# Output products of an attention in three passes of the round format, heads in turn

### What does this kernel compute?

```
heads, dim_head = (16, 64)                       # b=2, latents 1024 rows, context 77 rows, D=256
q = ln_lat @ Wq
kv = jnp.concatenate([xn, ln_lat], axis=1) @ Wkv
weight = einsum('bhld,bhnd->bhln', q * scale, k * scale)      # masked
weight = softmax(weight, axis=-1)
out = einsum('bhln,bhnd->bhld', weight, v)
out = out.transpose(0, 2, 1, 3).reshape(b, l, heads * dim_head)
return out @ Wout                                # (b, 1024, 1024) @ (1024, 256)
```

### Which lines change?

The output products, before in f32 (`o_raw` by `wop`), are made from two fp32r parts of each operand: high by high, low by high, high by low, accumulated in PSUM. ScalarE's copies now write the high parts, rounded to fp32r; VectorE makes the low parts. The two heads' products are issued in turn, in two banks, and both banks are reported ready at the end; "cmax" is issued in turn as well. The first product with the values of a unit now waits for VectorE's low part.

```diff
-        wop = al.sb("wop", [P, D])
+        wop_h = al.sb("wop_h", [P, D], F32R)
+        wop_l = al.sb("wop_l", [P, D], F32R)
...
-        o_raw = al.sb("o_raw", [P, TB])
+        o_h = al.sb("o_h", [P, TB], F32R)
+        o_l = al.sb("o_l", [P, TB], F32R)
... ScalarE
-                                nc.scalar.activation(wop[:, :].unsqueeze(1), wo[:, ds(p, 1), :], ACT.Copy).then_inc(wop_done, 1)
+                                act.wait_ge(wop_low, p)
+                                nc.scalar.activation(wop_h[:, :].unsqueeze(1), wo[:, ds(p, 1), :], ACT.Copy).then_inc(wop_done, 1)
...
-                    nc.scalar.activation(o_raw[:, :], po[:, :], ACT.Copy).then_inc(o_copied, 1)
+                    nc.scalar.activation(o_h[:, :], po[:, :], ACT.Copy).then_inc(o_copied, 1)
... VectorE
+            def low_outputs(units):
+                dve.wait_ge(o_copied, units + 1)
+                nc.vector.tensor_tensor(o_l[:, :], po[:, :], f32(o_h[:, :]), ALU.subtract).then_inc(o_low, 1)
...
                 for j in range(UNITS):
                     u = p * UNITS + j
                     was = (j - 1) % UNITS
+                    low_outputs(u)
                     for kind, i in orders[j]:
...
+                        if j == 1 and (kind, i) == ("max", 5):
+                            dve.wait_ge(wop_done, p + 1)
+                            nc.vector.tensor_tensor(wop_l[:, :].unsqueeze(1), wo[:, ds(p, 1), :],
+                                                    f32(wop_h[:, :]).unsqueeze(1), ALU.subtract).then_inc(wop_low, 1)
... TensorE
-                elif kind == "cmax":
-                    rows = rows_of[i]
-                    for tile in range(4):
-                        last = pe.matmul(bank[:, tile * CP:(tile + 1) * CP],
-                                         qh[unit % 2][rows, tile * P:(tile + 1) * P], kh[kslot][rows, S:S + CP],
-                                         start=(tile == 0), stop=True, skip_group_check=True)
...
-                elif kind == "out":
-                    pe.wait_ge(o_copied, units + 1)
-                    rows = rows_of[i % 2]
-                    for tile in range(2):
-                        local = 2 * (i // 2) + tile
-                        last = pe.matmul(bank[:, tile * D:(tile + 1) * D], o_raw[rows, local * P:(local + 1) * P],
-                                         wop[rows, :], start=(tile == 0), stop=True, skip_group_check=True)
+            def head_pair(kind, i, slots, unit, kslot, units):
+                if kind == "cmax":
+                    for tile in range(4):
+                        for h in range(2):
+                            last = pe.matmul(side[slots[h]][:, tile * CP:(tile + 1) * CP],
+                                             qh[unit % 2][rows_of[h], tile * P:(tile + 1) * P],
+                                             kh[kslot][rows_of[h], S:S + CP],
+                                             start=(tile == 0), stop=True, skip_group_check=True)
+                            if tile == 3:
+                                last.then_inc(side_ready, 1)
+                else:
+                    pe.wait_ge(o_low, units + 1)
+                    for tile in range(2):
+                        local = i + tile
+                        for m, (o, w) in enumerate(((o_h, wop_h), (o_l, wop_h), (o_h, wop_l))):
+                            for h in range(2):
+                                last = pe.matmul(side[slots[h]][:, tile * D:(tile + 1) * D],
+                                                 o[rows_of[h], local * P:(local + 1) * P], w[rows_of[h], :],
+                                                 start=(tile == 0 and m == 0), stop=(m == 2), skip_group_check=True)
+                                if tile == 1 and m == 2:
+                                    last.then_inc(side_ready, 1)
...
                             if i == 0:
-                                pe.wait_ge(o_copied, u + 1)
+                                pe.wait_ge(o_low, u + 1)
```

More of the change, by code:

```diff
@@ L514, in attention_phase @@
         wop_done = al.sem("wop_done")
+        wop_low = al.sem("wop_low")
+        o_low = al.sem("o_low")
         mask_in = al.sem("mask_in")
@@ L584, in _ @@
                 nc.gpsimd.memset(f32(qm[s][:, :]), 0.0).then_inc(qm_zero, 1)
-            nc.gpsimd.memset(wop[:, :], 0.0)
+            nc.gpsimd.memset(f32(wop_h[:, :]), 0.0)
+            nc.gpsimd.memset(f32(wop_l[:, :]), 0.0)
             nc.gpsimd.memset(acc[1][:, :, :], 1.0)
@@ L681, in _ @@
             nc.vector.memset(keep[:, :, :], 0.0)
-            nc.vector.memset(o_raw[:, :], 0.0).then_inc(init_dve, 1)
+            nc.vector.memset(po[:, :], 0.0)
+            nc.vector.memset(f32(o_h[:, :]), 0.0)
+            nc.vector.memset(f32(o_l[:, :]), 0.0).then_inc(init_dve, 1)
             dve.wait_ge(mask_in, 32)
@@ L767, in _ @@
                         n += 1
+                        if j == 1 and (kind, i) == ("max", 5):
+                            dve.wait_ge(wop_done, p + 1)
+                            nc.vector.tensor_tensor(wop_l[:, :].unsqueeze(1), wo[:, ds(p, 1), :],
+                                                    f32(wop_h[:, :]).unsqueeze(1), ALU.subtract).then_inc(wop_low, 1)
             end = PAIRS * JOBS + PRO
+            low_outputs(PAIRS * UNITS)
             job("sum", 0, end, 0, None, None, None)
@@ L824, in job @@
                         last = pe.transpose(bank[:, t * P:(t + 1) * P], o_sum[:, t * P:(t + 1) * P], ident[:, :])
-                elif kind == "out":
-                    pe.wait_ge(o_copied, units + 1)
-                    rows = rows_of[i % 2]
-                    for tile in range(2):
-                        local = 2 * (i // 2) + tile
-                        last = pe.matmul(bank[:, tile * D:(tile + 1) * D], o_raw[rows, local * P:(local + 1) * P],
-                                         wop[rows, :], start=(tile == 0), stop=True, skip_group_check=True)
-                return last
+                return last
+            def head_pair(kind, i, slots, unit, kslot, units):
[10 more added lines that the diff above has]
+                    pe.wait_ge(o_low, units + 1)
+                    for tile in range(2):
+                        local = i + tile
[6 more added lines that the diff above has]
+                                    last.then_inc(side_ready, 1)
             def scores(j, t):
@@ L862, in _ @@
                     pe.wait_ge(side_done, PRO_SPLITS - 1)
+                if kind == "cmax":
+                    if i == 0:
+                        head_pair(kind, 0, (n % SIDE_BANKS, (n + 1) % SIDE_BANKS), 0, 0, None)
+                    continue
                 job(kind, i, n % SIDE_BANKS, i if kind == "q" else 0, 0, None, 1).then_inc(side_ready, 1)
@@ L884, in side_job @@
                     def side_job(kind, i, n):
+                        together = kind in ("cmax", "out")
+                        if together and i % 2:
+                            return
                         bank_free(n)
@@ L910, in side_job @@
                             if j == 1:
-                                pe.wait_ge(wop_done, p + 1)
-                        job(kind, i, n % SIDE_BANKS, unit, kslot, pslot, units).then_inc(side_ready, 1)
+                                pe.wait_ge(wop_low, p + 1)
+                        if together:
+                            head_pair(kind, i, (n % SIDE_BANKS, (n + 1) % SIDE_BANKS), unit, kslot, units)
+                        else:
+                            job(kind, i, n % SIDE_BANKS, unit, kslot, pslot, units).then_inc(side_ready, 1)
                     pe.wait_ge(row_in, u * 32 + 32)
@@ L932, in _ @@
             job("inv", 0, 1, 0, None, None, end + 1).then_inc(side_ready, 1)
[L933 to L936, removed]
+            for i in (0, 2):
+                pe.wait_ge(side_done, end + i + 1)
+                head_pair("out", i, ((2 + i) % SIDE_BANKS, (3 + i) % SIDE_BANKS), 0, None, PAIRS * UNITS)
 E = 8
```

### Where does the old version spend its time?

How to read it: one execution, slowest core, us unless ns; L and a number is a source line. 1 busy time by engine, 2 the same in 40 slices (tenths; PEclk the granted TensorE clock), 3 DMA queues, 4 the chain that set the end, 5 groups by cost and what they waited for, 6 DMA issues and landing times. The chain is left out here.

```text
span 1555.0 us, 24542 instructions
## 1 busy us (share of the span) xinstructions
PE 1337.9 (86%) x8338; PEld 827.9 (53%) x8349; DVE 973.9 (63%) x1751; ACT 677.1 (44%) x897; POOL 709.1 (46%) x323
## 2 busy tenths in 40 slices
PE   5969999999999999999999999979997767579208
PEld 4745545555555555555555555547665555468108
DVE  5266565566656655556556656563787698565984
ACT  5224344344443443444444434335554443347754
POOL 3416666667577576676676666632001322101000
PEclk9979999999999999999999999979998788889659
DMA  5420000000000000000000000032002000000001
GB/s 202 176 60 1 16 15 0 15 15 0 15 15 0 15 15 2 13 15 15 0 15 15 0 15 0 0 107 75 1 1 95 1 1 1 1 1 0 0 1 55
DMA packets 38113, 38.34 MB, mean 25 GB/s; under 512 B 2606, under 2 KB 34714, under 8 KB 38068
## 3 DMA queue, kind: packets, MB, share of 16 engines
q1 hardware_dynamic: 38068, 37.75, 7.4%
HBM read 26.49 MB, written 11.12 MB: 24 GB/s over the span
## 5 line engine op out<-in xcount | busy, mean ns | idle before, releaser
L607 POOL TENSOR_TENSOR att_acc<-att_acc,att_probs 128x1024 f32<-128x1024 f32 (+1 forms) x224 | 531.3, 2372 | 89.9 <-ACT att_probs L655 55.0
L711 DVE TENSOR_REDUCE att_mx<-att_side 128x1 f32<-128x512 f32 x528 | 338.9, 686 | 83.3 <-PE att_side L801 82.1
L655 ACT ACTIVATE att_probs<-att_sc 128x1024 f32<-128x1024 f32 x256 | 261.7, 1025 | 193.3 <-PE att_sc L842 185.1
L850 PE MATMUL att_po<-att_probs,att_v 128*64 128x512 f32 (+1 forms) x1152 | 268.4, 601 | 0.0
L602 POOL TENSOR_TENSOR att_acc<-att_probs 128x1024 f32<-128x1024 f32 x32 | 76.3, 2385 | 236.1 <-ACT att_probs L655 236.1
L850 PEld LDWEIGHTS att_po<-att_probs,att_v 128*64 128x64 f32 (+1 forms) x1152 | 74.1, 136 | 141.3 <-issue 130.9
L737 DVE SCALAR_TENSOR_TENSOR res_x<-att_side,att_o_inv,res_x 128x256 f32<-128x256 f32 x264 | 115.6, 479 | 35.4 <-PE att_side L830 25.1
L842 PE MATMUL att_sc<-att_qh,att_kh 64*128 64x512 f32 (+1 forms) x576 | 126.1, 433 | 5.1 <-ACT att_probs L655 3.3
L801 PE MATMUL att_side<-att_kh,att_qh 64*128 64x512 f32 x528 | 122.7, 461 | 6.5 <-DVE att_mx L711 5.4
L842 PE MATMUL att_sc<-att_qh,att_kl 64*128 64x512 f32 (+1 forms) x576 | 115.0, 394 | 0.0
L842 PE MATMUL att_sc<-att_qm,att_onesr 64*128 64x512 f32 (+1 forms) x576 | 114.1, 390 | 0.0
(11 more groups left out here) (314 smaller groups left out, 2421.1 us busy)
## 6 DMA issues: line engine op xcount, KB each, us to landing
v_scratch<-val_vs SPq DMA_DIRECT2D x16, 512.0 KB
att_v<-v_scratch SPq DMA_DIRECT2D x16, 512.0 KB
moe_raw<-w_upT SPq DMA_DIRECT2D x2, 1408.0 KB
res_x<-x SPq DMA_DIRECT2D x4, 512.0 KB, 6.6
moe_raw<-w_downT SPq DMA_DIRECT2D x2, 1024.0 KB, 6.3
out<-res_x SPq DMA_DIRECT2D x4, 512.0 KB, 2.9
att_qm<-att_maxrow SPq DMA_DIRECT2D x66, 2.0 KB
wv_raw<-L_xattn_Wkv SPq DMA_DIRECT2D x1, 1024.0 KB
```

What stands on the lines that cost most here:

```text
L607: nc.gpsimd.tensor_tensor(a[0:rows, :, :], a[0:rows, :, :], slot[0:rows, :, :], ALU.add).then_inc(acc_done, 1)
L655: nc.scalar.activation(dst, src, ACT.Exp).then_inc(exp_done, 1)
L711: nc.vector.tensor_reduce(mx[:, 4 * head + tile, half:half + 1], bank[:, :], AX.X, ALU.max).then_inc(side_done, 1)
L850: last = pe.matmul(po[rows_of[h], :], v[j // 2][0:rows, t, rows_of[h]], pr[0:rows, h, :], start=(t == 0), stop=(t == NKT - 1), skip_group_ ...
```

### How fast was the old version?

| | before |
|---|---|
| median of 3 runs | 1550.94 us (1549.66 to 1556.2) |
| the profiled execution | 1556.73 us, span 1555.0 us |
| TensorE products (PE) busy | 1337.9 us, 86% |
| VectorE (DVE) busy | 973.9 us, 63% |
| ScalarE (ACT) busy | 677.1 us, 44% |
| GpSimd (POOL) busy | 709.1 us, 46% |
| granted TensorE clock from 590 to 646 us | 1.00 |

### What was predicted before the run?

The prediction took the first attention's 32 units, run in sequence on TensorE with the next unit's maxima paced by VectorE, as the bound. 8 us less and 11 to 15 more than 1550.94 us, partly hidden in waits, gave 1554 us (1543 to 1564).

### Did it help?

Run time went up by 1.0%.

| | before | after |
|---|---|---|
| median | 1551.28 us (6 runs, 1549.39 to 1557.12) | 1567.17 us (6 runs, 1566.11 to 1571.79) |
| ratio | | 1.0105, 95% interval 1.0082 to 1.0128 |
| the profiled execution | 1556.73 us, span 1555.0 us | 1571.79 us, span 1570.0 us |
| busy PE / DVE | 1337.9 / 973.9 us | 1332.2 / 1004.3 us |
| blocks of instructions loaded in the whole kernel | 27 | 90 |

The kernel became 1.05% slower, 16 us. TensorE is busy 6 us less and yet the span grew.

What follows compares the result with a forecast made beforehand.

Steps and rivals of the forecast that it cites:

- four costs: Added time in the first attention: 3 us, 5 us, up to 3 us and up to 4 us, together 11 to 15 us.
- The length of an output block: Output products on TensorE: six pairs of single passes take 0.8 to 1.0 us, making each block 0.15 to 0.35 us shorter.
- The first block of a unit gains nothing, its updates start up to 0.15 us later: Next work on its banks waits for VectorE's four updates; only the second block gains, about 0.25 us x 32 = 8 us.
- The context maxima in turn: In each unit: first head ready about 0.1 us later, and TensorE waits for their result anyway; 3 us.
- VectorE's rest of the outputs: Seam between units: one operation like the 0.69 us one fills a gap, pushes the maxima by 0.1 to 0.2 us; 5 us.
- The rest of the output weights: Low part of the output weights: eight operations of some 0.35 us, costing up to 3 us.
- the first block's later updates: VectorE's updates after a unit's first output block start up to 0.15 us later, as both heads become ready together; up to 4 us.
- the strongest way to the other side: Output blocks take 0.7 us, updates start earlier, both blocks of a unit save 0.4 us: 13 us net, 1538 us.

### Why was the prediction wrong?

The prediction said 1554 us (1543 to 1564), slightly slower; the kernel took 1567.2 us. It leaned to the right side for the wrong reasons: the terms that it set against the change cost nothing, and the one that made the loss was not in it. Even by its own terms the sum leaned high: two of its four costs were "up to", so its costs were 8 to 15 us and not 11 to 15.

**The main cause was missing: the step that failed is a term left at nothing.** The prediction has no term for the instructions that the change adds to TensorE's loop (1587 before, 1643 after in a pass). With them the loop's code no longer stays loaded from pass to pass: nine blocks of 16 KB are loaded in each of the seven passes after the first (63 packets between 200 and 1000 us, before 1). The jump back takes 3.8 to 4.3 us instead of 0.2 us. TensorE's products pause 1.6 to 2.1 us there and then run some 3.4 us at the lower granted clock (0.51 over the 3.5 us after one jump), in which a product of 512 columns takes 0.63 instead of 0.39 us. Together that is 3.8 us a pass, about 27 us. With the loop moved to a block's start, all else equal, the changed kernel took 1541.0 us, 26 us less; moved to slot 230 of a block of 256 instructions it took 1587.5 us. And the kernel before, moved to slot 230, had the same loads and pauses (1587.6 us in the profiled run, with six of seven jumps stalled).

By the count of instructions the changed loop touches seven blocks from a block's start and eight from slot 230. Where it lay by itself can be estimated from the trace: after five of the seven jumps a second wait comes 67 instructions on, and 51 on with the start at slot 230, so it began 16 slots earlier, near slot 214, and reached into an eighth block too. That nine blocks are loaded and not eight fits the load that starts just before the jump: it is read here as the block behind the loop. The exact edge is not shown. If the loop of the kernel before began at the same slot, it would end some ten instructions into an eighth block, and it had no loads in its passes.

**Mechanics of the work.** The rows for this are the timelines of a unit before,

```profile
612.62 0.87 DVE L714 TENSOR_REDUCE att_mx<-att_side 128x4 f32<-128x312 f32 x2 [2.87 <-PE att_side L806]
...
618.33 1.94 PE L850 MATMUL att_po<-att_probs,att_v 128*64 128x512 f32 x8
...
620.20 0.50 PE L842 MATMUL att_sc<-att_qh,att_kh 64*128 64x512 f32 x2
...
648.08 1.14 PE L830 MATMUL att_side<-att_wop,att_o_raw 64*128 64x256 f32 x8
...
649.15 1.94 PE L850 MATMUL att_po<-att_probs,att_v 128*64 128x512 f32 x8
```

and those of the changed kernel with its loop at a block's start, where no stall hides them:

```profile
606.76 0.64 PE L847 MATMUL att_side<-att_kh,att_qh 64*128 64x78 f32 x8
...
607.43 0.87 DVE L722 TENSOR_REDUCE att_mx<-att_side 128x4 f32<-128x312 f32 x2 [2.86 <-PE att_side L847]
...
608.57 0.08 PEld L824 LDWEIGHTS att_side<-res_ident,att_negmax 128*8 128x8 f32 x1 [0.69 <-DVE att_negmax L727]
...
608.96 0.39 PE L859 MATMUL att_side<-att_wop_h,att_o_h 64*128 64x256 f32 x2
...
609.85 0.50 PE L816 MATMUL att_side<-res_yh,att_wh 128*128 128x512 f32 x1
609.94 1.86 DVE L745 SCALAR_TENSOR_TENSOR res_x<-att_side,att_o_inv,res_x 128x256 f32<-128x256 f32 x4 [0.68 <-PE att_side L859]
...
611.85 0.39 PE L859 MATMUL att_side<-att_wop_h,att_o_h 64*128 64x256 f32 x2 [0.35 <-DVE res_x L745]
...
614.63 0.49 PE L873 MATMUL att_sc<-att_qh,att_kh 64*128 64x512 f32 x2
...
615.45 0.69 DVE L761 TENSOR_TENSOR att_o_l<-att_po,att_o_h 128x512 fp32r<-128x512 f32 x1 [0.64 <-ACT att_o_h L682]
...
616.09 1.97 DVE L719 TENSOR_REDUCE att_mx<-att_side 128x1 f32<-128x512 f32 x3
```

- The length of an output block was estimated at 0.8 to 1.0 us instead of 1.15 us. It is 0.91 us for the second block of a unit (452.43 to 453.34 in the changed kernel at its own place), before 1.14 us (617.19 to 618.33). That step held.
- "The first block of a unit gains nothing, its updates start up to 0.15 us later" was wrong. VectorE's updates began 1.14 us after the block's first product before (614.14 to 615.28) and begin 0.98 us after it now (608.96 to 609.94), although both heads become ready at the end. They start 0.16 us earlier, and so does the second block, which waits for them. Both blocks gain: 0.16 + 0.23 us in units without new keys, 0.16 + 0.16 us in the others, where the second block was 1.07 us before (648.08 to 649.15). Over 32 units that is 11 us, and 11 us is what the two kernels with their loops at a block's start differ by (1551.8 and 1541.0 us). The prediction counted 8 us, for the second block alone.
- The context maxima in turn were charged 3 us. VectorE's reductions still start 0.67 us after the first product, as before (611.95 to 612.62), and TensorE's wait for the result is 0.69 us, before 0.68 us. The cost is nil, where the prediction had TensorE pass on 0.1 us a unit.
- VectorE's rest of the outputs was charged 5 us. It fits the gap exactly: ScalarE's copy, then 0.69 us of subtraction, and the first maximum of the next unit starts 1.46 us after the unit's first product, before 620.20 to 621.66, which is 1.46 us too. Without that subtraction the changed kernel took 1566.8 us, no different from 1567.2 us, and its units away from the jump 25.77 and 30.50 us, against 25.78 and 30.51 us with it.
- The rest of the output weights and the first block's later updates, 7 us together, don't show either. The weights' rest takes VectorE 1.10 us each time, not the 0.35 us that was assumed, and still the unit that makes it gained 0.40 us, the most but one of the four; the updates start earlier, not later.

So the strongest way to the other side that the prediction named, both blocks of a unit gaining through an earlier start of the updates, was what the work did, at half the size named: 0.32 to 0.39 us a unit, not 0.8. It subtracted 12 us of costs that did not come, so that its net gain of 13 us lies near the 11 us of the work by luck.

### What carries over to other kernels?

When a change adds instructions to an engine's loop, count that engine's instructions in a pass and the instruction packets of the DMA between passes; here a loop that had stayed loaded was loaded whole again, not in proportion to what was added, and the loss stood at the jump back, as a long jump instruction and idle time on "issue", while the work itself had become 11 us faster. Compare the unit times one by one: here the change of the work made all four 0.3 to 0.4 us shorter, and the stall touched only the two beside the jump. Before giving a change up for being slower, move the loop to a block's start and time it again.

### What was not expected of the hardware?

- A loop of 1643 instructions is loaded whole, nine blocks of 16 KB in every pass, when it is badly placed, and not at all when it begins at a block's start; 26 us lie between.
- The same loop can stall at six jumps and not at another (81 = 27 + 6 x 9 loads in one execution of the kernel before, placed at slot 230), and one execution of that program out of four took 1552.9 us where the others took 1580.8 to 1599.8 us.
- A pause of 1.6 to 2.1 us in TensorE's products at the jump is followed by about 3.4 us at the lower of the two granted clocks, which costs about as much again.
- The place matters beyond the number of blocks: slot 230 cost the changed kernel 20 us more than the place that it had, with 90 loads in the whole kernel in both. It had a second pause of 1.3 to 2.9 us after each jump, and 6.8 to 10.2 us at the lower clock. That the short rest of the first block brings the second pause is argued from the trace, not tested.
